# Inverse roots of q and k as one power each, another head of the loads and another static order in an eight-core attention and feed-forward kernel

## The chip, the cores and the metric

The program runs on the 8 cores of one Trainium2 chip. Each core computes 2 of the 16 sequences and exchanges nothing with the others. The metric is the device time of the slowest core, in microseconds (us). The kernel before takes 120.89 us (median of 3 runs, 120.79 to 120.97).

## The reference, cut to what matters

```python
for each sequence x of 256 tokens x 128:                       # 16 of them
    q = x @ w_dec                                              # first block, on the normed x
    s = tanh(concat(x, softmax(mask(q @ x.T)) @ x) @ w_out.T + b_out)
    for l in range(2):                                         # second block, two layers
        h = shift_token(x)                                     # half of the features one token later
        q, k, v = split(h @ wqkv[l])                           # 8 heads of 64
        q = l2norm(q) * q_scale[l];  k = l2norm(k) * k_scale[l]
        q, k = rotary_xpos(q, k)
        x = x + local_attention(8 * q, k, v) @ wo[l]           # windows of 64 and the one ahead
        h = layernorm(shift_token(x))
        a, g = split(h @ w1[l] + b1[l])
        x = x + (a * gelu(g)) @ w2[l] + b2[l]
    out = x_in + silu(x) * s                                   # both blocks read the layer norm of x_in
```

The change concerns l2norm: for each token and each of 8 heads, q and k are multiplied by 1/sqrt(sum of 64 squares). The division by the norm is done after the rotation, which doesn't change the norm's place in the result.

## The kernel before, in words

A core holds 4 tiles of 128 tokens (tile u = 0 to 3), and two layers make 8 passes, n = 0 to 7, with n = 4 layer + tile. All intermediate data stay on the chip. Each engine runs one long list of steps. A table of numbers, `ORDER`, gives each step and each of its n a rank, and `in_order` sorts the steps of one engine by rank, so the order on each engine is fixed ahead. Between engines every step waits on semaphores.

The way of one pass n through the engines is:

- PE transposes the normed tile (`x_transpose`, L984), ACT copies it shifted by one token and rounded (`token_shift`, L559 and L560, `hT_hi`), and DVE computes what the rounding left (`hT_rest`, L779, `hT_lo`). PE then makes each of q, k and v from three products (`project`, L997 to L1005): both halves of h with rounded weights, and the rounded h with the weights' remainder. ACT rounds the weights (`round_weights`, L547). The remainder is made by DVE for k and q of layer 0 (`split_first`, L769) and by POOL for the other four (`split_weights`, L454).
- ACT squares q and k (L576, L570), DVE sums the squares (L802, L788) and keeps them above 1e-24 (`q_clip` L809, `k_clip` L796). DVE multiplies q and k by the rotation's tables (L818, L819, L827, L828), and POOL adds the two parts (`q_sum` L482, `k_sum` L495).
- The inverse root is made in six instructions for each of q and k. ACT takes a logarithm (`q_ln` L596, `k_ln` L582) and an exponential of its half with the sign turned (`q_invert` L604, `k_invert` L590), and POOL betters this guess by one Newton step of four instructions of 128x8 (`newton_step`, L461 to L467). POOL multiplies the rotated q and k by it (`q_norm` L488, `k_norm` L501).
- PE transposes q and k, multiplies them (`scores`), DVE takes maxima (L835), ACT exponentials (`exps`, L637), PE transposes these and multiplies by v, then by wo. DVE adds x (L862). Layer norm, two products with gelu between them (L1185, L674, L885, L1194) and another sum end the pass. The inverse deviation of a layer norm is a sum and a power on POOL (`inverse_std`, L444 and L446).

The first block's steps (`dec_...`) stand among the first two passes. While PE has nothing to do in the first 23 us, `keep_busy` (L964) issues 50 products of zeros, 256 columns each.

ACT's functions need tables. Before, `with_tables` asks for a set by hand at the head of a step, ahead of the step's waits:

```python
def exps(n, e):
    with_tables(EXP_SET)
    if n >= 2:
        act.wait_ge(pT_ready, 2 * n - 3 + e)
    act.wait_ge(nmax_ready, 2 * n + e + 1)
```

All loads from memory are issued by SP: the first two tiles of x, the identity for the transposes, k's weights, q's weights, the rotation's tables, v's weights, and so on.

Of the kernel before, what the change touches and what calls it, by code (L numbers as in the profile page):

```python
# [8 lines left out]
ALU = mybir.AluOpType  # L9
ACT = mybir.ActivationFunctionType  # L10
AXX = mybir.AxisListType.X

CORES = 8
# [23 lines left out]
EXP_SET = "natural_log_exp_and_others"  # L37
GELU_SET = "gelu_and_others"
# [12 lines left out]
        "keep_busy": [1, 2, 3, 4, 5, 6, 7, 8, 9, 11, 12, 13, 15, 16, 17, 18, 20, 23, 26, 27, 28, 29, 30, 32, 34, 35,  # L51
        40, 41, 42, 44, 46, 47, 55, 56, 57, 59, 60, 62, 72, 73, 74, 81, 83, 98, 99, 111, 112, 113, 115, 135],
        "x_transpose": [22, 39, 92, 110, 280, 330, 403, 455],
        "k_project": [50, 101, 140, 198, 286, 337, 414, 463],
        "q_project": [48, 76, 121, 156, 290, 342, 417, 466],
        "dec_tokens": [66, 152],
        "dec_query": [64, 131],
        "v_project": [84, 106, 164, 253, 302, 372, 430, 501],
        "dec_scores": [93, 177],
        "dec_transpose": [116, 194],  # L60
        "q_transpose": [118, 160, 210, 260, 346, 393, 472, 511],
        "dec_context": [125, 207],
        "k_transpose": [136, 173, 221, 283, 361, 410, 481, 519],
        "scores": [146, 182, 230, 312, 380, 441, 490, 536],
        "p_transpose_even": [161, 201, 249, 349, 400, 476, 508, 549],
        "p_transpose_odd": [168, 217, 255, 351, 407, 478, 513, 553],
        "apply_values": [188, 240, 296, 369, 421, 493, 524, 561],
        "output": [213, 266, 333, 398, 456, 516, 545, 578],
        "shift": [223, 275, 341, 404, 468, 541, 559, 584],
        "norm_transpose": [239, 294, 356, 420, 507, 558, 585, 599],  # L70
        "up": [246, 251, 264, 300, 305, 309, 363, 366, 376, 424, 426, 437, 522, 526, 531, 562, 567, 576, 590, 592,
        602, 604, 607, 610],
        "down": [271, 317, 389, 445, 539, 587, 613, 617],
        "keep_busy_late": [566, 621, 622, 624],
        "round_weights": [31, 38, 54, 228, 232, 265],
        "token_shift": [25, 43, 97, 114, 282, 332, 408, 458],
        "k_square": [61, 109, 147, 216, 292, 344, 419, 474],
        "dxw_copy": [75, 165],
        "q_square": [52, 90, 137, 191, 297, 348, 434, 469],
        "dq_copy": [68, 148],  # L80
        "dec_masks": [70],
        "v_copy": [94, 133, 183, 279, 306, 377, 450, 532],
        "win_masks": [122],
        "dec_exps": [104, 187],
        "dpT_copy": [120, 200],
        "q_copy": [124, 167, 214, 276, 350, 405, 477, 515],
        "k_copy": [141, 178, 225, 287, 365, 416, 485, 523],
        "exps_even": [155, 193, 243, 335, 395, 461, 500, 543],
        "exps_odd": [159, 203, 247, 339, 399, 465, 506, 548],
        "p_copy_even": [169, 219, 269, 354, 411, 480, 518, 552],  # L90
        "p_copy_odd": [174, 222, 272, 357, 415, 482, 521, 557],
        "tanh": [293, 577],
        "o_copy": [208, 262, 328, 391, 438, 512, 537, 575],
        "norm_copy": [241, 298, 360, 422, 517, 560, 588, 601],
        "gelu": [257, 259, 268, 303, 310, 314, 370, 373, 382, 429, 432, 442, 525, 530, 535, 568, 571, 580, 596, 603,
        606, 609, 612, 615],
        "silu_tanh": [564, 593, 619, 626],
        "in_stats": [10, 21, 71, 77],
        "in_norm": [19, 33, 88, 103],
        "hT_rest": [36, 53, 105, 139, 285, 336, 412, 462],  # L100
        "tables": [49, 51, 176, 229],
        "k_rope": [91, 129, 157, 245, 295, 367, 423, 491],
        "k_sums": [65, 119, 166, 220, 308, 375, 433, 487],
        "k_clip": [85, 127, 171, 224, 319, 387, 439, 494],
        "q_sums": [69, 123, 162, 202, 318, 355, 446, 483],
        "dec_bias": [80, 172],
        "q_clip": [79, 128, 175, 211, 321, 358, 448, 486],
        "q_rope": [58, 108, 143, 206, 299, 359, 440, 475],
        "dec_max": [100, 184],
        "dec_inverse": [138, 196],  # L110
        "dec_add": [150, 212],
        "max_even": [151, 189, 238, 326, 388, 452, 495, 540],
        "max_odd": [154, 192, 242, 331, 392, 459, 499, 542],
        "x_add": [218, 273, 338, 402, 464, 520, 550, 583],
        "ffn_stats": [226, 281, 343, 409, 471, 547, 569, 586],
        "ffn_norm": [235, 289, 353, 418, 504, 555, 579, 597],
        "hidden": [261, 263, 270, 304, 313, 316, 374, 383, 384, 431, 436, 443, 528, 533, 538, 572, 581, 582, 598,
        605, 608, 611, 614, 616],
        "ffn_add": [278, 324, 396, 451, 544, 591, 618, 623],
        "half_answer": [546, 594, 620, 627],  # L120
        "gated_sum": [574, 600, 625, 628],
        "inverse_std": [14, 24, 78, 87, 231, 284, 347, 413, 479, 551, 573, 589],
        "split_weights": [63, 254, 267, 291],
        "k_sum": [117, 158, 195, 258, 301, 371, 427, 509],
        "k_inverse": [102, 149, 204, 248, 329, 397, 453, 502],
        "q_inverse": [95, 142, 185, 236, 334, 379, 460, 492],
        "q_sum": [67, 134, 170, 215, 307, 368, 444, 484],
        "q_norm": [107, 153, 190, 244, 340, 385, 467, 496],
        "k_norm": [126, 163, 209, 277, 352, 401, 473, 514],
        "add_b2": [274, 288, 345, 406, 470, 554, 556, 595],  # L130
        "inverse_sums": [197, 250, 311, 378, 425, 503, 527, 563],
        "norm_values": [199, 252, 315, 381, 428, 505, 529, 565],
        "o_transpose": [205, 256, 320, 386, 435, 510, 534, 570],
        "split_first": [37, 45],
        "k_ln": [89, 144, 180, 234, 322, 390, 447, 497],
        "k_invert": [96, 145, 186, 237, 325, 394, 449, 498],
        "q_ln": [82, 130, 179, 227, 323, 362, 454, 488],
        "q_invert": [86, 132, 181, 233, 327, 364, 457, 489],
# [16 lines left out]
def program(nc, x, identity, rotate, decode, late, wqkv, wo, w1, b1, w2, out):  # L155
    with ExitStack() as ctx:
# [8 lines left out]
        x_in = sb("x_in", [P, NT, D])  # L165
# [6 lines left out]
        ident = sb("ident", [P, P])  # L172
# [32 lines left out]
        warm = sb("warm", [P, 512], BF16)  # L205

# [19 lines left out]
        k_log = sb("k_log", [P, 2, HEADS])  # L226
        q_log = sb("q_log", [P, 2, HEADS])
        k_guess = sb("k_guess", [P, 2, HEADS])
        q_guess = sb("q_guess", [P, 2, HEADS])
        newton = sb("newton", [P, 2, 3, HEADS])  # L230
# [44 lines left out]
        identity_loaded = sem("identity_loaded")  # L275
# [48 lines left out]
        k_logged = sem("k_logged")  # L324
        q_logged = sem("q_logged")
        k_guessed = sem("k_guessed")
        q_guessed = sem("q_guessed")
        k_step = sem("k_step")
        q_step = sem("q_step")
# [67 lines left out]
        def _(sp):  # L397

            xt = x.rearrange("(n p) d -> p n d", p=P)

# [11 lines left out]
            sp.dma_start(x_in[:, TPS:NT, :], xt[:, TPS:NT, :]).then_inc(x_loaded[1], 16)  # L412
# [25 lines left out]
        def _(pool):  # L438
# [10 lines left out]
            def split_weights(k):  # L449


                l, i = (k + 2) // 3, WEIGHT_ORDER[(k + 2) % 3]
                pool.wait_ge(w_rounded, k + 3)
                pool.tensor_tensor(wqkv_lo[:, l, i], wqkv_sb[:, l, i], wqkv_hi[:, l, i],  # L454
                                   ALU.subtract).then_inc(w_split[1], 1)

            def newton_step(n, i, square, guess, dst, step):


                y, (a, b, c) = guess[:, n % 2], [newton[:, i, j] for j in range(3)]  # L460
                pool.tensor_tensor(a, square[:, n % 2], y, ALU.mult).then_inc(step, 1)  # L461
                pool.wait_ge(step, 3 * n + 1)
                pool.tensor_tensor(b, a, y, ALU.mult).then_inc(step, 1)
# [871 lines left out]
```

## Time and profile before

| what | value |
|---|---|
| median of 3 runs | 120.89 us |
| the profiled execution | 121.16 us |
| its span on the slowest core (core 2) | 119.4 us |
| spans of the 8 cores | 117.3 to 119.4 us |
| PE busy | 107.1 us (90%), 1132 products |
| ACT busy | 93.7 us (79%), 251 instructions |
| DVE busy | 83.1 us (70%), 229 instructions |
| POOL busy | 66.6 us (56%), 136 instructions |

The span runs from the first to the last instruction of a core. 1.8 us of the execution's time lie around it. The engines work at the same time, so the shares don't add up, and a share is a mean over stages that differ. Busy PE counts the 50 products of zeros too.

### The profile page before, as it was taken

What the parts mean: (1) busy time and instruction counts of PE and PEld (TensorE: products, weight loads), DVE (VectorE), ACT (ScalarE), POOL (GpSimd) and SP (SyncE); (2) the same over time, 40 slices, a digit from 0 to 9 for tenths busy, and PEclk for the clock granted to TensorE, in tenths of its full rate; (3) what the DMA queues carried; (4) which work ended last, traced back from release to release, by engine and by line L of the source; (5) the groups of instructions that cost most, each with busy time, mean ns of one, the idle gap of its engine ahead of it and who ended that gap; (6) DMA issues with size and microseconds to landing.
All of it is one profiled execution on the core that took longest, in us unless ns stands there. A gap on an engine that the chain in (4) does not pass through costs nothing.

```text
span 119.4 us, 3322 instructions; the slowest of 8 cores (117.3 to 119.4 us)
## 1 busy us (share of the span) xinstructions
PE 107.1 (90%) x1132; PEld 88.3 (74%) x1134; DVE 83.1 (70%) x229; ACT 93.7 (79%) x251; POOL 66.6 (56%) x136
## 2 busy tenths in 40 slices
PE   6669999999997899899899999989879899998990
PEld 4447768778797798688678797977678778787770
DVE  1366999999697764599758944996894057274782
ACT  4074779969999799769999899999949989982550
POOL 0220889989685899773785864447988100520300
PEclk9985999999999999999999999999999999999999
DMA  2699995130000000300000120000000004000001
GB/s 64 124 310 340 297 266 170 61 70 3 5 0 3 5 0 0 77 18 0 0 0 11 35 54 0 5 0 0 0 5 0 0 5 89 3 5 25 6 16 44
DMA packets 3744, 6.33 MB, mean 53 GB/s; under 512 B 542, under 2 KB 1694, under 8 KB 3728
## 3 DMA queue, kind: packets, MB, share of 16 engines
q1 hardware_dynamic: 3728, 6.12, 18.0%
q8 instruction: 9, 0.15, 0.5%
q14 instruction: 7, 0.06, 0.1%
HBM read 4.79 MB, written 0.26 MB: 42 GB/s over the span
## 4 chain that ended last, share of the span: by engine, by line
PE 54%; DVE 14%; ACT 11%; issue 8%; POOL 7%; DMA 3%; DVEq 1%; ACTq 0%; POOLq 0%
PE psum L1185 7%; PE psum L1116 6%; PE psum L1133 4%; PE psum L1095 4%; PE psum L997 3%; POOL rstd L446 3%; PE psum L1002 3%; PE psum L1124 3%; PE psum L1005 3%; DMA x_in<-in_x 3%; PE psum L1194 2%; ACT L525 2%; PE psum L1081 2%; PE psum L1048 2%; ACT pT L646 2%
## 5 line engine op out<-in xcount | busy, mean ns | idle before, releaser
L637 ACT ACTIVATE prob<-psum,nmax 128x128 f32<-128x128 f32 x64 | 17.5, 384 | 1.7 <-DVE nmax L835 1.4
L444 POOL TENSOR_SCALAR var_eps<-mean_var 128x1 f32<-128x1 f32 x12 | 2.8, 234 | 22.8 <-DVE mean_var L750 22.7
L1185 PE MATMUL psum<-hnT,w_sb 128*114 128x128 f32 (+1 forms) x96 | 14.4, 284 | 0.5 <-DVE hidT L885 0.3
L525 ACT ACT_TABLE_LOAD x10 | 12.8, 1283 | 0.9 <-PEq L1328 0.7
L1185 PEld LDWEIGHTS psum<-hnT,w_sb 128*114 128x114 f32 (+1 forms) x96 | 11.7, 177 | 2.4 <-issue 1.5
L482 POOL TENSOR_TENSOR qa<-qa,qb 128x512 f32<-128x512 f32 x8 | 10.2, 1274 | 3.6 <-DVE qb L819 3.6
L495 POOL TENSOR_TENSOR ka<-ka,kb 128x512 f32<-128x512 f32 x8 | 10.3, 1284 | 3.3 <-DVE kb L828 3.3
L997 PE MATMUL psum<-wqkv_hi,hT_hi 128*128 128x512 f32 x24 | 11.7, 489 | 0.3 <-ACT hT_hi L560 0.3
L835 DVE TENSOR_REDUCE nmax<-psum 128x4 f32<-128x512 f32 x16 | 10.3, 685 | 1.8 <-PE psum L1086 1.7
L885 DVE SCALAR_TENSOR_TENSOR hidT<-psum,b_sb,gl 114x128 f32<-114x128 f32 (+1 forms) x24 | 8.1, 348 | 4.2 <-ACT gl L674 3.9
L964 PE MATMUL psum<-warm 128*128 128x256 bf16 x50 | 9.3, 338 | 1.2 <-DVE warm L729 1.2
L674 ACT ACTIVATE gl<-psum,b_sb 114x128 f32<-114x128 f32 (+1 forms) x24 | 8.6, 366 | 2.2 <-PE psum L1185 1.2
L1002 PE MATMUL psum<-wqkv_lo,hT_hi 128*128 128x512 f32 x24 | 9.7, 404 | 0.0
L1095 PE MATMUL psum<-ident,prob 128*128 128x128 f32 x64 | 9.5, 277 | 0.1
L1117 PE MATMUL psum<-v_sb,pT 128*64 128x65 f32 x128 | 9.2, 225 | 0.0
L1133 PE MATMUL psum<-wo_sb,oT 128*128 128x128 f32 x64 | 8.8, 281 | 0.3 <-ACT oT L653 0.3
L646 ACT ACTIVATE pT<-psum 128x512 f32<-128x512 f32 x16 | 9.0, 617 | 0.2
L488 POOL TENSOR_TENSOR qa<-qa,q_rnorm 128x512 f32<-128x512 f32 x8 | 8.3, 1043 | 0.9
L501 POOL TENSOR_TENSOR ka<-ka,k_rnorm 128x512 f32<-128x512 f32 x8 | 8.3, 1042 | 0.5
L1005 PE MATMUL psum<-wqkv_hi,hT_lo 128*128 128x512 f32 x21 | 8.5, 404 | 0.0
L964 PEld LDWEIGHTS psum<-warm 128*128 128x128 bf16 x50 | 5.9, 123 | 3.5 <-DVE warm L729 1.2
L1133 PEld LDWEIGHTS psum<-wo_sb,oT 128*128 128x128 f32 x64 | 7.8, 192 | 0.8 <-ACT oT L653 0.5
(132 smaller groups left out, 314.6 us busy)
## 6 DMA issues: line engine op xcount, KB each, us to landing
wqkv_sb<-in_wqkv SPq DMA_DIRECT2D x6, 256.0 KB, 10.0
v_mid<-v_sb SPq DMA_DIRECT2D x8, 130.0 KB, 2.3
w_sb<-in_w SPq DMA_DIRECT2D x1, 682.0 KB
wo_sb<-in_wo SPq DMA_DIRECT2D x1, 512.0 KB, 10.9
late_sb<-in_late SPq DMA_DIRECT2D x1, 450.5 KB, 10.0
decode_sb<-in_decode SPq DMA_DIRECT2D x1, 448.0 KB, 7.3
rotate_sb<-in_rotate SPq DMA_DIRECT2D x1, 384.0 KB, 6.3
w_sb<-in_w SPq DMA_DIRECT2D x1, 342.0 KB
```

Source lines behind the costliest of these rows:

```text
L495: pool.tensor_tensor(ka[:, n % 2], ka[:, n % 2], kb[:, n % 2], ALU.add).then_inc(k_summed, 1)
L525: act.preload_act_table_set(name)
L637: ins = act.activation(prob[:, n % 2, e, j * P:(j + 1) * P], S[e][:, j * P:(j + 1) * P], ACT.Exp, bias=nmax[:, n % 2, e, j:j + 1])
L646: act.activation(pT[:, n % 2, e, :], S[e], ACT.Copy).then_inc(pT_copied, 1)
L835: dve.tensor_reduce(nmax[:, n % 2, e, :], S[e].rearrange("p (j k) -> p j k", j=4), AXX, ALU.max, negate=True).then_inc(nmax_ready, 1)
L964: pe.matmul(S_EVEN[:, 0:2 * P], warm[:, 0:P], warm[:, 0:2 * P], start=True, stop=True)
L997: pe.matmul(bank, hi, wqkv_hi[:, l, i], start=True, stop=False)
L1002: last = pe.matmul(bank, hi, wqkv_lo[:, l, i], start=False, stop=n == 0)
L1005: last = pe.matmul(bank, lo, wqkv_hi[:, l, i], start=False, stop=True)
L1095: ins = pe.transpose(S[e][:, c * P:(c + 1) * P], prob[:, n % 2, e, c * P:(c + 1) * P], ident[:])
L1133: ins = pe.matmul(O[:, 0:D], oT[:, n % 2, c, :], wo_sb[:, l, c, :], start=c == 0, stop=c == NCH - 1)
L1185: ins = pe.matmul(bank[0:H, cols], w1_sb[:, l, f], hnT[:, n % 2], start=True, stop=True)
```

## The change

The diff, with the table of ranks cut to a few lines (all ranks are new):

```diff
 ORDER = {
-        "keep_busy": [1, 2, 3, 4, 5, 6, 7, 8, 9, 11, 12, 13, 15, 16, 17, 18, 20, 23, 26, 27, 28, 29, 30, 32, 34, 35,
...
-        "split_weights": [63, 254, 267, 291],
-        "split_first": [37, 45],
+        "exp_table": [230],
+        "split_weights": [217, 277, 290],
+        "split_first": [42, 53, 97],
...
-        x_in = sb("x_in", [P, NT, D])
+        x_in = sb("x_in", [P, NT + 1, D])
+        ident = x_in[:, TPS, :]
...
-            sp.dma_start(x_in[:, 0:TPS, :], xt[:, 0:TPS, :]).then_inc(x_loaded[0], 16)
-            sp.dma_start(ident[:], identity).then_inc(identity_loaded, 16)
-            load_wqkv(0)
+            sp.dma_start(x_in[:, 0:TPS + 1, :], x[:, 0:TPS + 1, :]).then_inc(x_loaded[0], 16)
+            sp.dma_start(rotate_sb[:], rotate).then_inc(rotate_loaded, 16)
             load_wqkv(1)
-            sp.dma_start(rotate_sb[:], rotate).then_inc(rotate_loaded, 16)
             load_wqkv(2)
...
             def k_inverse(n):
 
-                pool.wait_ge(k_guessed, n + 1)
-                newton_step(n, 0, k_ssq_c, k_guess, k_rnorm, k_step).then_inc(k_rnorm_ready, 1)
+                pool.wait_ge(k_ssq_ready, n + 1)
+                pool.tensor_tensor(k_rnorm[:, n % NT, :], k_ssq_c[:, n % 2], minus_half[:],
+                                   ALU.pow).then_inc(k_rnorm_ready, 1)
...
-            with_tables(EXP_SET)
+            act.dma_start(wqkv_sb[:, 0, 1], wqkv[0][:, INNER:2 * INNER]).then_inc(wqkv_loaded[0], 16)
...
             def exps(n, e):
 
-                with_tables(EXP_SET)
                 if n >= 2:
...
+            def exp_table(_):
+
+                act.wait_ge(filled, 1)
+                act.activation(act_set[:, 1:2], act_set[:, 0:1], ACT.Exp)
```

`q_inverse` changes as `k_inverse` does. `newton_step`, `k_ln`, `k_invert`, `q_ln`, `q_invert` and every call of `with_tables` are gone, and the compiler places the loads of ACT's tables. The two sets were one with logarithm and exponential and one with gelu and tanh. The remainder of v's weights of layer 0 moves from POOL to DVE (`split_first` has three items). x lies in memory with its rows grouped by partition and the identity between the second and third tile, so that one load of 192 KB brings two tiles and the identity. `keep_busy` has 62 products instead of 50.

The head of the loads, on SP and on ACT. First before:

```order
L405 DMA x_in<-in_x 128x2x128
L406 DMA ident<-in_identity 128x128
L403 DMA wqkv_sb<-in_wqkv 128x512 x2
L409 DMA rotate_sb<-in_rotate 128x768
L403 DMA wqkv_sb<-in_wqkv 128x512
```

Then the change, SP's rows:

```order
L390 DMA x_in<-in_x 128x384
L391 DMA rotate_sb<-in_rotate 128x768
L387 DMA wqkv_sb<-in_wqkv 128x512 x2
L394 DMA decode_sb<-in_decode 128x896
L395 DMA x_in<-in_x 128x256
```

The rotation's tables stand ahead of q's weights now. k's weights are gone from SP and are ACT's first instruction, ahead of its first table load.

POOL around the inverse roots of pass 0 (`ka`, `kb`, `qa`, `qb` are the rotated parts, `q_rnorm` and `k_rnorm` the inverse roots). Before:

```order
L454 TENSOR_TENSOR wqkv_lo<-wqkv_sb,wqkv_hi 128x512 [waits w_rounded]
L482 TENSOR_TENSOR qa<-qa,qb 128x512 [waits qab_ready]
...
L461 TENSOR_TENSOR newton<-q_ssq_c,q_guess 128x8 [waits q_guessed]
L463 TENSOR_TENSOR newton<-newton,q_guess 128x8 [waits q_step]
L465 TENSOR_SCALAR newton<-newton 128x8 [waits q_step]
L467 TENSOR_TENSOR q_rnorm<-newton,q_guess 128x8 [waits q_step]
...
L488 TENSOR_TENSOR qa<-qa,q_rnorm 128x512 [waits q_rnorm_ready,q_summed]
L495 TENSOR_TENSOR ka<-ka,kb 128x512 [waits kab_ready]
L501 TENSOR_TENSOR ka<-ka,k_rnorm 128x512 [waits k_rnorm_ready,k_summed]
```

And in the change:

```order
L468 TENSOR_TENSOR ka<-ka,kb 128x512 [waits kab_ready]
L455 TENSOR_TENSOR qa<-qa,qb 128x512 [waits qab_ready]
...
L449 TENSOR_TENSOR q_rnorm<-q_ssq_c,minus_half 128x8 [waits q_ssq_ready]
L443 TENSOR_TENSOR k_rnorm<-k_ssq_c,minus_half 128x8 [waits k_ssq_ready]
L461 TENSOR_TENSOR qa<-qa,q_rnorm 128x512 [waits q_rnorm_ready,q_summed]
L474 TENSOR_TENSOR ka<-ka,k_rnorm 128x512 [waits k_rnorm_ready,k_summed]
```

The sum of k moved ahead of both inverses, v's remainder is gone from POOL, and each inverse is one instruction that waits for DVE alone.

ACT around the exponentials of the last pass (`gl` is gelu's result, `prob` the exponentials). Before:

```order
L674 ACTIVATE gl<-psum,b_sb 113x128 [waits up_ready,hid_ready]
L653 ACTIVATE oT<-psum 128x512 [waits y_ready,o_ready]
L525 ACT_TABLE_LOAD
L637 ACTIVATE prob<-psum,nmax 128x128 [waits nmax_ready,pT_ready]
```

And in the change:

```order
L589 ACTIVATE oT<-psum 128x512 [waits y_ready,o_ready]
L609 ACTIVATE gl<-psum,b_sb 113x128 [waits up_ready,hid_ready]
L573 ACT_TABLE_LOAD [waits nmax_ready]
L573 ACTIVATE prob<-psum,nmax 128x128 [waits pT_ready]
```

The load itself now carries the wait for the maxima. It is so at 4 loads ahead of exponentials, and at 5 ahead of gelu, where the load waits for the product (`up_ready`). There are 10 loads before and 10 in the change.

## Rows read from the trace of the kernel before

**Rows 1.** Busy time by stretch, core 2: stretch, its length, then engines, clock, DMA

```profile
core 2: us, PE busy (x) PEld busy (x) DVE busy (x) ACT busy (x) POOL busy (x), PEclk, DMA share, GB/s
13.00:30.00 17.00, 16.58 (x128) 12.90 (x126) 16.55 (x44) 14.19 (x46) 15.59 (x30) 1.00 0.45 134
55.00:80.00 25.00, 24.32 (x300) 20.58 (x290) 18.86 (x48) 23.78 (x58) 14.14 (x30) 1.00 0.05 13
80.00:105.00 25.00, 22.54 (x289) 19.03 (x288) 14.19 (x38) 22.16 (x58) 12.87 (x30) 1.00 0.06 13
```

**Rows 2.** The chain that ended last, core 2: start, us, what

```profile
0.73 3.01 DMA x_in<-in_x
...
3.75 0.29 DVE stats L758
...
12.43 1.28 POOL wqkv_lo L454
13.71 1.24 POOL qa L482
```

**Rows 3.** Spans of cores 0 and 4

```profile
core 0: 117.3 us, clock 1.000
...
core 4: 119.0 us, clock 1.000
```

**Rows 4.** Timeline of PE, cores 0 and 4 in turn: the first tile's transpose

```profile
4.82 0.48 PE L984 MATMUL psum<-ident,xn 128*128 128x128 f32 x1
...
5.68 0.48 PE L984 MATMUL psum<-ident,xn 128*128 128x128 f32 x1 [0.69 <-DVE xn L753]
```

**Rows 5.** Loads, core 2: issue on SP, median KB and landing, landings of wqkv_sb

```profile
1.21 0.45 SPq L406 DMA_DIRECT2D ident<-in_identity  x1
1.72 0.90 SPq L403 DMA_DIRECT2D wqkv_sb<-in_wqkv  x2
...
ident<-in_identity SPq DMA_DIRECT2D x1, 64.0 KB, 3.5
...
DMA to landing us min/median/max: 4.6/10.0/13.8
```

**Rows 6.** Timelines of PE and DVE, core 2: first zeros; remainders of two weights

```profile
1.18 3.68 PE L964 MATMUL psum<-warm 128*128 128x256 bf16 x17 [1.18 <-DVE warm L729]
...
8.08 1.39 DVE L769 TENSOR_TENSOR wqkv_lo<-wqkv_sb,wqkv_hi 128x512 fp32r<-128x512 f32 x2
```

**Rows 7.** Groups of POOL by shape: count, busy us, mean ns

```profile
L495 POOL TENSOR_TENSOR ka<-ka,kb 128x512 f32<-128x512 f32 x8 | 10.3, 1284 | 3.3 <-DVE kb L828 3.3
...
L446 POOL TENSOR_TENSOR rstd<-var_eps,minus_half 128x1 f32<-128x1 f32 x12 | 6.8, 569 | 1.0
...
L461 POOL TENSOR_TENSOR newton<-q_ssq_c,q_guess 128x8 f32<-128x8 f32 x8 | 1.6, 204 | 0.7 <-ACT q_guess L604 0.6
```

**Rows 8.** Timeline of POOL: first instructions of q's and k's Newton step, pass 0

```profile
16.61 0.20 POOL L461 TENSOR_TENSOR newton<-q_ssq_c,q_guess 128x8 f32<-128x8 f32 x1
...
17.62 0.20 POOL L461 TENSOR_TENSOR newton<-k_ssq_c,k_guess 128x8 f32<-128x8 f32 x1
```

**Rows 9.** Timeline of ACT: k's logarithm in passes 6 and 7

```profile
79.97 0.21 ACT L582 ACTIVATE k_log<-k_ssq_c 128x8 f32<-128x8 f32 x1
80.21 0.21 ACT L590 ACTIVATE k_guess<-k_log 128x8 f32<-128x8 f32 x1
80.33 0.58 ACT L612 ACTIVATE v_sb<-psum 128x512 f32<-128x512 f32 x1
...
88.54 0.21 ACT L582 ACTIVATE k_log<-k_ssq_c 128x8 f32<-128x8 f32 x1 [1.39 <-DVE k_ssq_c L796]
```

**Rows 10.** Timeline of ACT, DVE and PE around two table loads

```profile
98.51 1.28 ACT L525 ACT_TABLE_LOAD   x1
99.13 1.29 DVE L835 TENSOR_REDUCE nmax<-psum 128x4 f32<-128x512 f32 x2 [0.93 <-PE psum L1086]
99.92 2.17 ACT L637 ACTIVATE prob<-psum,nmax 128x128 f32<-128x128 f32 x8
...
75.00 1.28 ACT L525 ACT_TABLE_LOAD   x1
75.50 1.13 PE L1185 MATMUL psum<-hnT,w_sb 128*114 128x128 f32 x8
76.30 0.80 ACT L674 ACTIVATE gl<-psum,b_sb 114x128 f32<-114x128 f32 x2
```

More of the change, by code:

```diff
@@ L59 @@
[L59 to L76, printed above, removed]
@@ L89 @@
[L89 to L97, printed above, removed]
@@ L108 @@
[L108 to L117, printed above, removed]
@@ new lines @@
+        "k_project": [44, 90, 140, 223, 285, 345, 407, 469],
+        "q_project": [56, 87, 146, 171, 286, 342, 396, 454],
+        "dec_tokens": [73, 155],
+        "dec_query": [72, 153],
+        "v_project": [102, 115, 159, 257, 327, 390, 450, 504],
+        "dec_scores": [98, 178],
+        "dec_transpose": [119, 195],
+        "q_transpose": [126, 163, 199, 252, 339, 384, 437, 492],
+        "dec_context": [128, 202],
+        "k_transpose": [135, 176, 218, 280, 350, 403, 464, 502],
+        "scores": [149, 188, 227, 302, 361, 421, 478, 509],
@@ new lines @@
+        "o_copy": [201, 258, 310, 374, 433, 495, 519, 560],
+        "norm_copy": [240, 295, 348, 408, 475, 541, 554, 584],
+        "gelu": [256, 262, 267, 304, 313, 316, 366, 367, 377, 425, 426, 436, 508, 511, 520, 550, 558, 563, 566, 581,
+        586, 590, 593, 596],
+        "silu_tanh": [539, 576, 600, 607],
+        "in_stats": [10, 13, 76, 83],
+        "in_norm": [21, 26, 94, 116],
+        "hT_rest": [36, 74, 117, 143, 283, 338, 392, 451],
+        "tables": [45, 47, 194, 261],
+        "k_rope": [58, 127, 152, 249, 321, 380, 440, 477],
@@ new lines @@
+        "x_add": [214, 272, 320, 386, 446, 503, 525, 567],
+        "ffn_stats": [221, 279, 326, 395, 453, 529, 544, 571],
+        "ffn_norm": [229, 288, 336, 402, 466, 535, 548, 579],
+        "hidden": [259, 265, 269, 305, 317, 319, 368, 369, 378, 427, 429, 438, 514, 515, 522, 556, 561, 565, 575,
+        585, 588, 592, 595, 597],
+        "ffn_add": [276, 329, 383, 443, 533, 574, 599, 604],
+        "half_answer": [537, 577, 601, 608],
+        "gated_sum": [542, 582, 606, 609],
+        "inverse_std": [15, 20, 86, 91, 225, 284, 330, 397, 456, 532, 546, 573],
@@ L152, in in_order, with program @@
     return [(steps[name], item) for _, name, item in sorted(every)]
-def program(nc, x, identity, rotate, decode, late, wqkv, wo, w1, b1, w2, out):
+def program(nc, x, rotate, decode, late, wqkv, wo, w1, b1, w2, out):
     with ExitStack() as ctx:
@@ L723, in _ @@
                     "dpT_copy": dpT_copy, "dxw_copy": dxw_copy, "tanh": tanh,
+                    "exp_table": exp_table,
                     "silu_tanh": silu_tanh}):
@@ L1315 @@
     arrays = {
-        "identity": parts["identity"],
         "rotate": np.concatenate([parts[k] for k in ROTATE], axis=1),
@@ L1326 @@
     arrays = {f"in_{k}": np.ascontiguousarray(v) for k, v in arrays.items()}
-    x = np.ascontiguousarray(g["L0_attn_hidden_states"].reshape(CORES, SEQS * SEQ, D))
+    x = g["L0_attn_hidden_states"].reshape(CORES, NT, P, D).transpose(0, 2, 1, 3)
+    ident = np.broadcast_to(parts["identity"][None, :, None, :], (CORES, P, 1, P))
+    x = np.ascontiguousarray(np.concatenate([x[:, :, :TPS], ident, x[:, :, TPS:]], axis=2), dtype=np.float32)
     nc = bacc.Bacc("TRN2", target_bir_lowering=False, num_devices=CORES)
```

206 lines of the change are left out of this document (78 added, 128 removed).

## The prediction

> **What bounds the kernel now.** I read the busy times by stretch first, then the chain of waits, then the timelines at the places that the change touches. By stretch [rows 1], three things are to be seen. From 13 to 30 us DVE (16.55 of 17 us) and POOL (15.59) are full, and PE is kept full only by products of zeros; here passes 0 and 1 make their q and k, and what lengthens DVE's or POOL's list lengthens the way. From 55 to 80 us PE (24.32 of 25) and ACT (23.78) are both full. From 80 to 105 us neither is (22.54 and 22.16), so engines wait for each other. The chain [rows 2] begins with the load of x, which lands at 3.74 us, 3.01 us after its issue at 0.73, and then goes through DVE's statistics, v's remainder on POOL (12.43) and q's sum behind it (13.71). The start is carried to the end: core 4 makes its first transpose 0.86 us later than core 0 (5.68 against 4.82) [rows 4], and its span is 1.7 us longer at the same clock [rows 3].
>
> The sum is made against the profiled execution: 121.16 us, of which 119.4 are the span and 1.8 lie around it. The median of the runs, 120.89, is 0.27 lower. A measurement of this kernel can tell a change of some 0.2% (0.24 us) from none.
>
> **The first loads.** Two loads on SP become one of 192 KB, and k's 256 KB are issued by ACT at the same time, not third on SP at 1.72 us [rows 5]. The statistics of tile 0 now wait for the identity too, which before landed 3.5 us after its issue at 1.21, at 4.7, 0.97 after x. One issue of 0.45 us is saved, so I take x at 4.2: **+0.5 us**. The lower end is 0 (x as now). The upper is the landing of k's weights: the shortest way of the six, 4.6 us from 1.72, gives 6.3, where x, identity and k's weights were all there, hence +2.5. The price is on the chain in full.
>
> **The head's order.** Both statistics of the first load now come before both norms, so tile 1's norm needn't wait for tile 0's and is some 0.9 us earlier. K's products are made before q's. Against this DVE gets v's remainder, 1.39 us for two, so 0.7 us [rows 6], in its full stretch. Both lie on DVE's list; I take **0**, between -0.9 and +0.7. The 12 added products of zeros cost 0.22 us each at the slow clock (3.68 us for 17 [rows 6]), but 14 of the 62 stand between the first transpose and k's first product, where PE waits for the rounded weights: **0**, at most +1.0 where the clock is still slow there. The step `exp_table` gets no load of its own and is one tiny instruction on ACT: 0.
>
> **The power on POOL.** A Newton step holds POOL for 1.01 us (16.61 to 17.62 [rows 8]; its four instructions take 0.2 us each). No row shows a power of 128x8. One of 128x1 takes 0.57 us, a product of 128x8 0.20 [rows 7]. The low end is 0.58: sums of 512 columns take 1.28 us, 2.1 ns a column, and seven more columns at that rate are nothing. The high end lets every column cost what the first does beyond a product, 0.37 us, and gives 0.20 + 8 x 0.37 = 3.1. I take 1.5 us, a little above the geometric middle (1.3), because one column of a power already costs nearly three times eight columns of products, so it is the power and not the instruction that costs. That is 0.5 us more for each of 16. Three passes follow each other before the feed-forward steps give POOL pauses: 6 x 0.5 = 3.0 us more, less 1.3 for v's remainder, which leaves POOL, and k's sum of pass 0 now fills a time in which POOL waited. I count a third of the 1.7 left: **+0.5 us**. At 0.58 the same working gives -1.2, at 3.1 four inverses of passes 0 and 1 stand in a row in the scores' way: 4 x 2.1 - 1.3 = +7.1.
>
> **The relief of ACT.** 32 instructions go. They take 0.21 us each, but the next one starts 0.12 to 0.24 us later [rows 9], 0.17 in the middle. Layer 0's lie where ACT is not full (14.19 of 17 us [rows 1]) and are off the path. Layer 1's 16 give 2.7 us, and with them goes the wait of 1.39 us in which ACT's list stood behind k's logarithm of pass 7 [rows 9]. PE stays full beside half of it, so I take half of 4.1: **-2.1 us**, between -4.1 and 0.
>
> **The table loads behind the waits.** The number stays at 10, each 1.28 us. Before, a load stood ahead of its step's waits, and ran while the data were made. At 98.51 it ran beside the maxima, and the exponentials began at 99.92, 0.14 after the first maxima (half of 1.29 us from 99.13) were there [rows 10]. With the wait on the load they begin at 99.78 + 1.28, 1.15 us later. At 75.00 the load ran until the first products of the feed-forward step; these are there at some 76.1, and gelu would begin at 77.4 instead of 76.30: 1.1 [rows 10]. There are six such places: 0.7, 0.7, 0.8 and 1.15 us before exponentials, 1.1 and 1.1 before gelu, in all 5.6. At the other three the data were early. Behind the late load ACT's whole list waits, and PE for it. The new order can put other work between, so I take half: **+2.8 us**, between 0 and 5.6. Late next are the transposes of the probabilities on PE.
>
> **The sum**: 0.5 + 0 + 0.5 - 2.1 + 2.8 = +1.7 us, 122.9 against the profiled execution's 121.16, and **122.6 us** against the median. Its own range, with the middle halves of the bounds, is 121.2 to 124.6.
>
> **The rivals.**
>
> 1. *ACT's relief counts in full and the loads are hidden* (faster). The new order has other work of ACT ahead of some loads, so that the data are there when their turn comes, and ACT, which is full from 55 to 80 us, gives back all of its 4.1 us: 0.5 + 0.5 - 4.1 = -3.1, **117.8**. For it speaks that ACT and PE are full together, so that a shorter ACT lets PE close its gaps; against it that PE's own work allows at most 3.1 us of gaps from 55 to 105 us [rows 1]. It decides from the point at which less than 1.1 us of the 5.6 of loads ends a wait.
>
> 2. *The power costs hardly more for eight columns than for one* (no change). By the sums' 2.1 ns a column it takes 0.58 us, POOL's stretch shortens, and 0.5 - 1.2 - 2.1 + 2.8 = 0: **120.9**. Against it: the first column's 0.37 us is 170 times the sums' rate. The Trainium skill has such a rule in the GPSIMD Engine Reference, Performance versus the Vector engine: a software loop with some 2.6 cycles for each element of a partition. The sums' row agrees with it; for a power no row here shows it.
>
> 3. *k's weights hold up x* (slower still). They move at the same time on the same engines, and x lands at 6.3: +2.5 in place of +0.5, **124.6**. For it speaks the start's way to the end [rows 3, 4]; against it that x's request goes out no later than k's. The Trainium skill, Trainium Kernel Development and Optimization, Key Constraints, says that loads from several issuing engines share the same 16 DMA engines and interleave, and that only time of issue is saved, which speaks against this part of the change.
>
> 4. *The power costs 3.1 us* (slower by far). POOL then works 10.8 us for each pass where DVE works about 7, and the scores of pass 1 wait: 0.5 + 7.1 - 2.1 + 2.8 = +8.3, **129.2**.
>
> **How the numbers follow.** Forecast 0.45, rival 1 0.25, rival 2 0.12, rival 3 0.11, rival 4 0.07. ACT's part and the loads' part are of like size and opposite sign, so the forecast's side is its weak point. The range **117.8 to 126.0** leaves out rival 4 and half of rival 1's spread, some 0.2. Faster by over 0.2%: rival 1 and half of rival 2, 0.31. Within 0.2%: the rest of rival 2 and an edge of the forecast, 0.09. Slower: 0.60.
>
> **What would show it.** Right would be: powers of 128x8 near 1.5 us on POOL; x's first statistics near 4.2 us on most cores; ACT idle ahead of table loads, with DVE's maxima or PE's products named as what ended it, some 1 us at several places; no idle of ACT behind k_ssq_c. Rival 1 would show loads that follow ACT's work with no idle time, rival 2 a power under 0.7 us, rival 3 statistics after 5.5 us, rival 4 POOL without idle time to 40 us. The forecast fails if the maxima and products are there before the loads' turn, or if the power's price is far from 1.5.

## The result and the profile after

The changed kernel takes **125.64 us** (median of 4 runs, 123.96 to 126.22); the kernel before takes 120.93 beside it. The ratio is **1.031, 95% interval 1.0231 to 1.039**. The ratio leaves two disturbed runs out, which is why it is nearer than the medians to no change. The forecast was 122.6.

The profiled execution, at 126.22 the longest of the four, has a span of 124.3 us. The spans of its cores lie further apart than before, where cores 0 and 4 stood at 117.3 and 119.0 [rows 3]:

```profile
core 1: 120.3 us, clock 1.000
...
core 5: 124.3 us, clock 1.000
```

The chain of core 5 (start, length, what) answers to [rows 2]:

```profile
0.73 5.47 DMA x_in<-in_x
...
6.22 0.29 DVE stats L696
...
8.26 0.47 PE psum L922
8.74 2.99 PE psum L902 x14
11.72 0.43 PE psum L930
...
14.05 0.24 PE psum L930
...
16.79 1.27 POOL qa L455
...
19.76 2.05 POOL q_rnorm L449
21.81 0.05 POOL k_rnorm L443
21.86 1.53 issue
23.40 1.04 POOL qa L461
```

Three things are new. The load of x takes 5.47 us in place of 3.01. Fourteen products of zeros (L902) hold PE for 2.99 us between the first transpose and k's first product. Later POOL's two powers stand ahead of q's product with its inverse root: the stretch named issue, from 21.86, is the rest of k's power. The chain takes the zeros at their steps; PE's own rows, in experiment 5, have them a little longer.

POOL's groups by shape (count, busy us, mean ns), to be held against the Newton step of four times 0.2 us [rows 7, 8]:

```profile
L449 POOL TENSOR_TENSOR q_rnorm<-q_ssq_c,minus_half 128x8 f32<-128x8 f32 x8 | 13.6, 1699 | 3.2 <-DVE q_ssq_c L747 3.2
L443 POOL TENSOR_TENSOR k_rnorm<-k_ssq_c,minus_half 128x8 f32<-128x8 f32 x8 | 13.1, 1639 | 0.0
```

ACT's groups: exponentials and table loads, with the idle time ahead of them:

```profile
L573 ACT ACTIVATE prob<-psum,nmax 128x128 f32<-128x128 f32 x64 | 17.8, 376 | 4.0 <-DVE nmax L773 3.9
L609 ACT ACT_TABLE_LOAD x5 | 6.4, 1283 | 0.4 <-PE psum L1118 0.3
L573 ACT ACT_TABLE_LOAD x4 | 5.1, 1283 | 0.1
```

Nine table loads have 0.5 us of idle time ahead of them in all. The forecast expected some 1 us at several places. The busy times by stretch, core 5 [rows 1]:

```profile
core 5: us, PE busy (x) PEld busy (x) DVE busy (x) ACT busy (x) POOL busy (x), PEclk, DMA share, GB/s
...
30.00:55.00 25.00, 24.39 (x275) 20.53 (x274) 18.24 (x48) 22.75 (x62) 23.90 (x24) 1.00 0.06 13
55.00:80.00 25.00, 24.11 (x285) 20.52 (x285) 19.51 (x49) 21.48 (x51) 20.13 (x20) 1.00 0.06 13
```

From 55 to 80 us ACT is no longer full (21.48 of 25, before 23.78), but PE is as full as before and POOL has gone from 14.14 to 20.13.

**A split that every trace allows.** On each core three numbers add up to the span: X, the start of the first statistics; from X to the first exponentials; from there to the end. The last is the same on all eight cores within 0.3 us in every trace below but that of experiment 11 (1.45), so it shows what happens behind the head without the scatter of the loads. The mean of X repeats less well between traces: 3.01 to 3.21 with x and k's weights loaded as before, 4.52 to 4.88 with the changed head. Means over the eight cores of each profiled execution, in us, and the time of the runs:

```
kernel                          X (latest)    X to exps   exps to end   ratio to before
before                          3.16 (3.75)   21.43       93.62         1
changed                         4.88 (6.22)   23.00       94.01         1.031  [1.0231, 1.039]
1  k's weights by SP            3.68 (4.17)   23.00       94.00         1.0195 [1.0162, 1.0228]
2  x alone                      4.12 (4.53)   23.05       94.01         1.0248 [1.0201, 1.0296]
3  head's loads of before       3.16 (3.52)   23.26       94.00         1.0144 [1.0116, 1.0171]
4  tables ahead                 4.85 (5.92)   23.10       94.01         1.0279 [1.0224, 1.0335]
5  50 zeros                     4.52 (5.36)   23.50       94.02         1.0376 [1.0347, 1.0405]
6  powers as products           3.01 (3.21)   22.99       94.55         1.0226 [1.019, 1.0262]
8  power in before              3.21 (3.81)   22.45       99.63         1.063  [1.0596, 1.0664]
9  head's loads in before       4.60 (5.39)   21.66       93.68         1.023  [1.0185, 1.0275]
10 statistics first in before   3.15 (3.49)   21.07       93.65         0.9994 [0.9968, 1.002]
11 power, tables behind waits   3.21 (3.50)   22.35       103.22        1.0907 [1.0852, 1.0962]
12 relief undone                3.02 (3.26)   22.83       94.79         1.0231 [1.0192, 1.027]
```

On the slowest cores of the two profiles (core 2 before, core 5 after) the 4.9 us between the spans split into 2.47 (x: 3.75 to 6.22), 2.03 (to the exponentials: 21.99 to 24.02) and 0.40 (to the end).

### The profile page after: what moved, and what is told of

Read it like the earlier page. It is cut to its first block, busy times and chain, and to the rows that moved or that the text cites. A ratio compares the mean times of both kernels' runs of the same rounds, so it can differ in the third digit from the quotient of the medians.

```text
span 124.3 us, 3257 instructions; the slowest of 8 cores (120.2 to 124.3 us)
## 1 busy us (share of the span) xinstructions
PE 109.9 (88%) x1146; PEld 89.5 (72%) x1146; DVE 84.1 (68%) x231; ACT 89.0 (72%) x220; POOL 79.3 (64%) x87
## 4 chain that ended last, share of the span: by engine, by line
PE 54%; ACT 15%; DVE 10%; issue 7%; POOL 6%; DMA 4%; DVEq 1%; ACTq 0%; POOLq 0%
ACT prob L573 5%; PE psum L1118 5%; PE psum L1028 4%; DMA x_in<-in_x 4%; PE psum L930 4%; PE psum L1066 4%; PE psum L902 4%; PE psum L935 4%; PE psum L938 3%; PE psum L981 3%; DVE nmax L773 3%; PE psum L1049 2%; PE psum L1050 2%; PE psum L973 2%; PE psum L1127 2%
## 5 line engine op out<-in xcount | busy, mean ns | idle before, releaser
L449 POOL TENSOR_TENSOR q_rnorm<-q_ssq_c,minus_half 128x8 f32<-128x8 f32 x8 | 13.6, 1699 | 3.2 <-DVE q_ssq_c L747 3.2
L443 POOL TENSOR_TENSOR k_rnorm<-k_ssq_c,minus_half 128x8 f32<-128x8 f32 x8 | 13.1, 1639 | 0.0
L902 PE MATMUL psum<-warm 128*128 128x256 bf16 x62 | 12.0, 354 | 1.2 <-DVE warm L666 1.2
L902 PEld LDWEIGHTS psum<-warm 128*128 128x128 bf16 x62 | 7.6, 127 | 4.4 <-DVE warm L666 1.2
L483 POOL TENSOR_TENSOR x_res<-x_att,late_sb 128x128 f32<-128x128 f32 x8 | 3.3, 411 | 10.7 <-DVE x_att L800 10.7
L1028 PE MATMUL psum<-x_in,prob 128*128 128x128 f32 x64 | 9.4, 276 | 0.4 <-ACT prob L573 0.3
```

The costliest lines, as they stand in the source:

```text
L443: pool.tensor_tensor(k_rnorm[:, n % NT, :], k_ssq_c[:, n % 2], minus_half[:], ALU.pow).then_inc(k_rnorm_ready, 1)
L449: pool.tensor_tensor(q_rnorm[:, n % NT, :], q_ssq_c[:, n % 2], minus_half[:], ALU.pow).then_inc(q_rnorm_ready, 1)
L902: pe.matmul(S_EVEN[:, 0:2 * P], warm[:, 0:P], warm[:, 0:2 * P], start=True, stop=True)
L1028: ins = pe.transpose(S[e][:, c * P:(c + 1) * P], prob[:, n % 2, e, c * P:(c + 1) * P], ident)
```

## The experiments

**1 to 3: the loads at the head.** Three kernels undo one part or both:

```diff
 # 1
-            act.dma_start(wqkv_sb[:, 0, 1], wqkv[0][:, INNER:2 * INNER]).then_inc(wqkv_loaded[0], 16)
             sp.dma_start(x_in[:, 0:TPS + 1, :], x[:, 0:TPS + 1, :]).then_inc(x_loaded[0], 16)
+            load_wqkv(0)
             sp.dma_start(rotate_sb[:], rotate).then_inc(rotate_loaded, 16)
 # 2
-            sp.dma_start(x_in[:, 0:TPS + 1, :], x[:, 0:TPS + 1, :]).then_inc(x_loaded[0], 16)
+            sp.dma_start(x_in[:, 0:TPS, :], x[:, 0:TPS, :]).then_inc(x_loaded[0], 16)
+            sp.dma_start(ident, x[:, TPS, :]).then_inc(identity_loaded, 16)
```

The third has both edits. The rotation's tables stay ahead of q's weights in all three, as in the change.

> The changed kernel, but k's weights are issued by SP behind the merged load of x and the identity, and ACT issues no load. Theory (k's weights, issued at the same time, hold up x): the first statistics stand at 4.0 to 4.4 us on all eight cores instead of 4.05 to 6.22, and the time falls by 1.5 to 3 us, to 122.6 to 124.1. Rival (the merged load is late by its own size): the statistics stay near 6 us on some cores, and the time stays at 125 to 126.

> The changed kernel, but the identity is a load of its own behind x on SP, as before; k's weights are still issued by ACT. Theory (k's weights hold up x): x alone is still late on some cores, at 4.5 us or more, and the time falls by less than 1 us. Rival (size of the merged load): statistics at 2.8 to 3.7 us on all cores as before the change, and the time falls by 2 us or more, to 123.6 or less.

> The changed kernel with both parts of the head's loads undone: x alone, the identity alone, k's weights third on SP. Theory (the loads at the head are most of the loss): statistics at 2.8 to 3.7 us on all cores, and the time is 121 to 122.5. Rival (the power or the table loads are most of it): the time stays above 123.5 although x is as early as before.

Measured: 123.59, 123.76 and 122.87 us, beside 120.97 of the kernel before. With k's weights on SP the latest x is there at 4.17, not at 6.22. With x alone but k's weights on ACT it is there at 4.53. The latest core of each, DVE's timeline, first of the kernel 1:

```profile
4.17 0.29 DVE L696 BATCH_NORM_STATS2 stats<-x_in 128x6 f32<-128x128 f32 x1 [2.70 <-DMA x_in<-in_x]
```

and of kernel 2:

```profile
4.53 0.29 DVE L698 BATCH_NORM_STATS2 stats<-x_in 128x6 f32<-128x128 f32 x1 [3.05 <-DMA x_in<-in_x]
```

By the means of X, k's weights at the same time cost x 0.96 us (4.12 against 3.16) and the larger load 0.52 (3.68 against 3.16); together they cost 1.72, and 2.7 on the latest core. Neither pure theory holds: both parts count, k's weights for more. Undoing both takes the ratio from 1.031 to 1.0144, so these two parts cost some 2.0 us here; 122.87 lies between what theory and rival had named. What is left, 1.44%, lies behind x: 23.26 against 21.43 us to the exponentials.

Not all of that need be the new order. ACT, kernel 3, core 0, rounds k's weights at 6.79 and then stands still for q's:

```profile
9.48 0.63 ACT L514 ACTIVATE wqkv_hi<-wqkv_sb 128x512 fp32r<-128x512 f32 x1 [2.06 <-DMA wqkv_sb<-in_wqkv]
```

On the eight cores of kernel 3 this wait is 1.62 to 2.46 us. In the kernel before, where q's weights are asked for ahead of the rotation's tables, it is under 0.3 on four cores and 0.42 to 1.31 on the others. So with x early the next load is late, one that these kernels (and 6, 7 and 12) leave as the change has it. How much of the 1.44% it makes was not tried.

**9: the head's loads alone, the rotation's place with them, in the kernel before** (the order and the Newton step stay).

```diff
-            sp.dma_start(x_in[:, 0:TPS, :], xt[:, 0:TPS, :]).then_inc(x_loaded[0], 16)
-            sp.dma_start(ident[:], identity).then_inc(identity_loaded, 16)
-            load_wqkv(0)
+            sp.dma_start(x_in[:, 0:TPS + 1, :], x[:, 0:TPS + 1, :]).then_inc(x_loaded[0], 16)
+            sp.dma_start(rotate_sb[:], rotate).then_inc(rotate_loaded, 16)
             load_wqkv(1)
-            sp.dma_start(rotate_sb[:], rotate).then_inc(rotate_loaded, 16)
...
+            act.dma_start(wqkv_sb[:, 0, 1], wqkv[0][:, INNER:2 * INNER]).then_inc(wqkv_loaded[0], 16)
```

> The kernel before with the change's head of loads alone: x and the identity in one load, k's weights issued by ACT, rotate second on SP. If the loads cost what they cost in the changed kernel (1.031 against 1.0144 of the kernel before with both undone), 1.012 to 1.02 of the kernel before, 122.3 to 123.4. The prediction's +0.5: 121.4. The first statistics at 4 to 6 us instead of 2.8 to 3.75.

123.11 us beside 120.07, a ratio of 1.023: 2.8 us, more than expected even from experiments 1 to 3, and past the prediction's upper end of 2.5. By experiments 3 and 9 the head's loads cost 2.0 to 2.8 us.

**4 and 11: table loads ahead of or behind the waits.** Kernel 4 is the changed one with this in each step that needs a table (kernel 11 takes it out of the kernel of experiment 8, below):

```diff
             def exps(n, e):
+                with_tables(EXP_SET)
                 if n >= 2:
                     act.wait_ge(pT_ready, 2 * n - 3 + e)
```

> The changed kernel, but ACT's tables are loaded by hand ahead of each step's waits, as before the change. Theory of the prediction (loads behind waits cost 2.8 us of the path): the time falls to about 123. Rival (the data are there before the loads' turn; in the trace of the changed kernel nine of ten loads start without idle time of ACT ahead of them): the time falls by less than 0.5 us, to 125 or more.

> The kernel before with a power on POOL (1.063 of the kernel before), but ACT's tables no longer loaded by hand ahead of the waits: each load stands right before the first instruction that needs it, behind that step's waits. The prediction's term, worked out in the order of before: 2.8 us more, up to 5.6, so 1.086 (1.063 to 1.11). Theory (as in the changed order, where loading ahead gave nothing, the data are there before the load's turn): within 0.5 us, 1.06 to 1.067.

In the changed order loading ahead gives nothing that can be told: 94.01 us behind the exponentials either way, and ratios of 1.0279 and 1.031 with intervals that overlap. In the order of before the same edit the other way costs 3.59 us behind the exponentials (103.22 against 99.63), and the ratio goes from 1.063 to 1.0907, by 2.8% of the kernel before or 3.3 us. The groups of kernel 11 (core 4, its slowest; core 0 has 3.1 us in place of the first 4.4) show the idle time that the changed kernel lacks:

```profile
L624 ACT ACT_TABLE_LOAD x5 | 6.4, 1283 | 4.4 <-PE psum L1132 4.4
L588 ACT ACT_TABLE_LOAD x4 | 5.1, 1283 | 1.5 <-DVE nmax L782 1.4
```

and its timeline of ACT one place of it, where exponentials that need the table wait for maxima first and for the load then:

```profile
105.24 0.60 ACT L604 ACTIVATE oT<-psum 128x512 f32<-128x512 f32 x1
107.25 1.28 ACT L588 ACT_TABLE_LOAD   x1 [1.41 <-DVE nmax L782]
108.55 2.17 ACT L588 ACTIVATE prob<-psum,nmax 128x128 f32<-128x128 f32 x8
```

In the changed kernel a copy and a gelu of ACT stand in that place, and the load follows them without a gap:

```profile
102.79 0.37 ACT L609 ACTIVATE gl<-psum,b_sb 113x128 f32<-113x128 f32 x1
103.17 1.28 ACT L573 ACT_TABLE_LOAD   x1
```

So the price was real, and the new order hides all of it. The 3.3 us are not the whole price in the order of before: three loads ahead of exponentials stand late in kernel 8 already (experiment 8).

**12: the relief of ACT, undone.**

```diff
                 act.activation(k_sq[:, n % 2], heads(K), ACT.Square).then_inc(k_squared, 1)
+                small(4 * n)
...
+            def small(i):
+                act.wait_ge(filled, 1)
+                for j in (i, i + 1):
+                    act.activation(spare[:, j, :], minus_half[:], ACT.Square)
```

(and the same behind q's square).

> The changed kernel with the head's loads of before (1.0144 of the kernel before), and 32 small instructions of 128x8 put back on ACT, two behind each square of k and of q, with no wait of their own. The prediction's term (relief of ACT -2.1): 1.03 or more. Theory (in the new order PE's list, not ACT's, carries the chain from 30 us on, so that the relief is worth little): 1.014 to 1.019.

The 32 instructions are there:

```profile
L536 ACT ACTIVATE spare<-minus_half 128x8 f32<-128x8 f32 x32 | 5.1, 218 | 0.0
```

They cost 0.79 us behind the exponentials (94.79 against 94.00), and the way from x to the exponentials is no longer (22.83 against 23.26); the medians are 123.05 and 122.87. The ratios differ by more, 0.9%, but the kernel before took 120.07 us beside this kernel and 120.97 beside kernel 3. So the 32 instructions are worth between 0.2 and 1.0 us in this order, not 2.1, and not nothing either. They have no waits of their own, so what the wait behind k's logarithm would cost in this order is not shown.

**8: the power and the relief of ACT, in the kernel before.** Logarithms, exponentials of their halves and Newton steps go, one power each comes in; the order and the loads from memory stay.

```diff
-                newton_step(n, 0, k_ssq_c, k_guess, k_rnorm, k_step).then_inc(k_rnorm_ready, 1)
+                pool.tensor_tensor(k_rnorm[:, n % NT, :], k_ssq_c[:, n % 2], minus_half[:],
+                                   ALU.pow).then_inc(k_rnorm_ready, 1)
```

> The kernel before with one edit: the logarithms and exponentials on ACT and the Newton steps on POOL give way to one power each on POOL, in the order and with the loads of before; tables are still loaded ahead of the waits. The prediction's terms (power +0.5, relief of ACT -2.1): 119.3. Theory (the power's price on POOL in passes 0 and 1 is on the path, the relief of ACT gives little): 122.0 to 123.5.

128.14 us beside 120.36, a ratio of 1.063: far over both theories. One microsecond is lost before the first exponentials and six behind them, all through the span. What PE waited for (total us, times, longest):

```profile
PE psum L1002 <- POOL qa L478: 3.1, 4, 1.0
...
PE psum L1010 <- POOL ka L491: 1.5, 4, 0.6
```

In the kernel before PE waited for POOL once:

```profile
PE psum L1048 <- POOL ka L501: 0.3, 1, 0.3
```

So a power of 1.65 us stands in POOL's line where a Newton step of 1.01 stood, and the transposes of q and k on PE wait for the products behind it. From DVE's clip of q's sums to POOL's product with q's inverse root it takes 0.5 to 2.4 us longer than in the kernel before, in every one of the eight passes (core 3 here, core 2 there), also where POOL has pauses.

The edit moves something else too. Before, three of the table loads were asked for by k's logarithms, and ran before DVE's maxima were there; without logarithms the exponentials ask for them. ACT in pass 4 of the kernel before:

```profile
54.98 1.28 ACT L525 ACT_TABLE_LOAD   x1
...
58.18 2.17 ACT L637 ACTIVATE prob<-psum,nmax 128x128 f32<-128x128 f32 x8
```

and of kernel 8:

```profile
60.94 1.28 ACT L515 ACT_TABLE_LOAD   x1
62.24 2.18 ACT L599 ACTIVATE prob<-psum,nmax 128x128 f32<-128x128 f32 x8
```

The maxima begin at 56.95 and 59.73, so the exponentials come 1.23 us behind their start before and 2.51 in kernel 8. It is so in passes 4, 5 and 6, some 1.3 us each, 3.8 in all if every one counts, and two of the three loads are on kernel 8's chain. The six microseconds are therefore the power's and these loads' together; no run here parts them.

**6: the powers made cheap in the new order** (x and k's weights as in kernel 3; the same for q). This kernel leaves out the inverse root.

```diff
                 pool.tensor_tensor(k_rnorm[:, n % NT, :], k_ssq_c[:, n % 2], minus_half[:],
-                                   ALU.pow).then_inc(k_rnorm_ready, 1)
+                                   ALU.mult).then_inc(k_rnorm_ready, 1)
```

> The changed kernel with the head's loads of before (122.87), and each of the 16 powers of 128x8 on POOL replaced by a product of the same shape, so that q and k are scaled by another number than the inverse root (the output is not the reference's). Theory (POOL's list of passes 0 and 1 sets when the first scores come; it has four powers of 1.63 to 2.05 us in a row of sums and products): the first exponentials come 2.5 us or more earlier, and the time falls by 2 to 4 us, to 118.9 to 120.9. Rival (the new order or PE's own list sets it): less than 0.8 us.

123.15 us, no faster than the 122.87 with the powers. The first exponentials come 0.27 us earlier behind x, not 2.5, and the rest is 0.55 longer, for a reason that stays open. The theory that the powers in POOL's list carry this order falls. POOL now waits (us in total, times, longest):

```profile
POOL ka L471 <- DVE kb L768: 13.3, 4, 5.8
...
POOL qa L458 <- DVE qb L759: 7.2, 5, 2.0
```

against 7.5 and 1.3 us in experiment 3. The order puts the same DVE and PE work ahead of the first scores whether the power is dear or cheap. That it was laid out around a power's length would explain it, but no run shows that.

**7: the Newton step back, in the new order** (x and k's weights as in kernel 3; the steps' code is that of the kernel before).

```diff
+for i in "kq":
+    ORDER[i + "_ln"] = [r + 3.5 for r in ORDER[i + "_clip"]]
+    ORDER[i + "_invert"] = [r + 3.5 + 1 for r in ORDER[i + "_clip"]]
```

> The changed kernel with the head's loads of before (122.87), and the inverse roots made as before: logarithm and exponential on ACT, one Newton step of four instructions on POOL, tables loaded ahead of the waits; the rest of the new order stays. Theory (the power costs POOL 2.95 us more than Newton in passes 0 and 1, and ACT's relief is worth nothing behind them): 120.6 to 121.6. The prediction's terms (power +0.5, relief of ACT -2.1, loads behind waits +2.8): with all three undone 122.87 less 1.2, 121.7; with the loads found to be worth nothing, 124.5.

143.84 us: inconclusive, since the ranks that I gave the logarithms fall between gelu steps, and each changes the table:

```profile
L528 ACT ACT_TABLE_LOAD x20 | 25.7, 1283 | 1.1 <-PEq L1334 0.7
```

Twenty loads in place of ten. Only the head tells something: 23.04 us from x to the first exponentials, as with the powers. That agrees with experiment 6 that the inverse roots don't set this stretch in the new order.

**5: 50 products of zeros.** Twelve of the 14 between the first transpose (rank 24) and k's first product (44) go from the table.

```diff
-        "keep_busy": [... 19, 22, 23, 25, 28, 29, 30, 31, 32, 33, 35, 37, 38, 39, 40, 41, 43, 49, ...
+        "keep_busy": [... 19, 22, 23, 25, 43, 49, ...
```

> The changed kernel without 12 of the 14 products of zeros that stand on PE between the first tile's transpose and k's first product (50 in all, as before). Theory (on cores where x is late PE has idled, the zeros run at the slow rate, 14 in 2.99 us on core 5 against 1.69 on core 1, and k's first product waits for them): k's first product comes 1.2 to 1.6 us earlier on the late cores, hardly earlier on the others, and the time falls by 0.8 to 1.6 us, to 124.0 to 124.8. Rival (the prediction's 0: k's first product waits for the rounded weights anyway): within 0.4 us of 125.6. Second rival (with fewer products PE's clock is lower for longer): up to 1 us slower.

124.97 us beside 120.36, a ratio of 1.0376; no gain. The changed kernel's PE, cores 1 and 5 in turn (in brackets how long it had waited):

```profile
6.18 0.33 PE L922 MATMUL psum<-x_in,xn 128*128 128x128 f32 x1 [0.98 <-DVE xn L691]
6.34 1.69 PE L902 MATMUL psum<-warm 128*128 128x256 bf16 x14
...
8.26 0.47 PE L922 MATMUL psum<-x_in,xn 128*128 128x128 f32 x1 [3.07 <-DVE xn L691]
8.53 3.19 PE L902 MATMUL psum<-warm 128*128 128x256 bf16 x14
```

Where PE waited 3.07 us for x, the same 14 products take nearly twice as long. Five of the eight cores show the 3.19 us: the four on which x is latest, and core 2, where it was there at 4.08. Without twelve of them k's product starts earlier, but PE waits again, and its products stay slow for longer. Core 7 of kernel 5, timeline of PE:

```profile
7.40 0.33 PE L920 MATMUL psum<-x_in,xn 128*128 128x128 f32 x1 [2.24 <-DVE xn L689]
7.56 0.38 PE L900 MATMUL psum<-warm 128*128 128x256 bf16 x2
9.19 0.79 PE L928 MATMUL psum<-wqkv_hi,hT_hi 128*128 128x512 f32 x1 [1.24 <-ACT wqkv_hi L510]
```

and its busy times by stretch (the number behind POOL's is the granted clock):

```profile
10.00:12.00 2.00, 2.00 (x9) 1.42 (x9) 1.89 (x7) 1.04 (x4) 0.00 (x0) 0.50 0.77 234
12.00:14.00 2.00, 2.00 (x8) 1.20 (x8) 0.84 (x2) 0.78 (x3) 1.08 (x1) 0.50 1.02 328
```

A clock of 0.50, 1.2 of 2.4 GHz, for 4 us. X to k's square falls from 6.07 to 5.59 us, to q's square it rises from 7.54 to 8.04 (means of the eight cores). The zeros on the way cost time and save it further on; the mechanism that this experiment's second rival named is there too.

**10: one part of the head's order alone**, in the kernel before: the statistics of tile 1 right behind those of tile 0.

```diff
-        "in_stats": [10, 21, 71, 77],
+        "in_stats": [10, 10.5, 71, 77],
-        "inverse_std": [14, 24, ...
+        "inverse_std": [14, 14.5, ...
```

> The kernel before with one part of the head's new order alone: the statistics of tile 1 right behind those of tile 0 on DVE, and both reciprocal deviations in a row on POOL. The prediction's lower bound of that part, tile 1's norm 0.9 us earlier, would give up to 0.9 us, 120.0; theory (DVE's list is full behind it and nothing waits for tile 1 so early): within 0.3 us of the kernel before.

The trace gains 0.36 us to the exponentials (21.07 against 21.43), the runs nothing that can be told (0.9994, 0.9968 to 1.002). No version here beats the kernel before.

## Why the prediction was right or wrong

The sign was right, and the time lies in the range given, but outside the forecast's own range (121.2 to 124.6), and several steps missed.

- **The first loads, +0.5: the step that failed most.** It took x at 4.2, by the issue saved and one more landing. Measured were 4.05 to 6.22 in the changed kernel, and a price of 2.0 to 2.8 us (experiments 3 and 9). That is the upper end that the prediction had worked out from k's landing. The argument against rival 3, that x's request goes out no later than k's, was wrong: going out at the same time doesn't keep x's bytes ahead. The Trainium skill, Trainium Kernel Development and Optimization, Key Constraints, says that such loads interleave on the same engines; experiment 2 agrees, with x 0.96 us later when only k's weights move beside it. By the mark set for rival 3, statistics after 5.5 us, two of eight cores show it (6.11 and 6.22) and a third nearly (5.40).
- **The power, +0.5.** The size was near: 1.64 to 1.70 us, taken as 1.5. What it does was not. "I count a third" stood on POOL's pauses from pass 3 on; in experiment 8 q's product comes later in every pass, pauses or not. Together with the relief of ACT, and with the three table loads that move with the logarithms, it costs 7.5 us in the order of before, against 0.5 - 2.1 forecast; the power's own share is open. That this is near the +7.1 kept for a power of 3.1 us is chance. In the new order a cheap instruction in the power's place gains nothing (experiment 6). What experiment 3 leaves, 1.44% or 1.7 us, holds power, order, relief, table loads and the rotation's place, where the terms without the first loads gave 1.2. That the two lie so near is luck: the table loads' +2.8 was 0.0, and the instructions of the relief gave less than half of -2.1.
- **The relief of ACT, -2.1.** Too large: 0.2 to 1.0 us for the instructions in the new order (experiment 12; the wait counted with them was not tried). PE is busy 24.11 of 25 us from 55 to 80, so a shorter ACT has few gaps to close.
- **The table loads, +2.8.** Of the right size in the order it was worked out in (3.3 us with a power in place, experiment 11, and some more within experiment 8) and 0.0 in the new one (experiment 4). The sentence that the new order can put other work between was to count in full. Rival 1 had this half right; its other half, 4.1 us from ACT, fell.
- **The zeros, 0.** On five of eight cores they run slowly and stand in the way, as the bound of +1.0 said, but taking them out moves the loss to q's products (experiment 5): the 0 stands, for a reason that the prediction had not named.
- **The head's order, 0.** Its one part tried alone gives 0.36 us in the trace and nothing in the time. The new order as a whole takes 1.6 us longer from x to the exponentials even with the powers cheap; which of its moves does that was not taken apart. One candidate is a load: the rotation's tables ahead of q's weights, for which the prediction has no term. Kernel 6 too waits 1.27 to 1.61 us for q's weights.
- Rival 2 fell with the measured power, 1.7 us in place of 0.58. The Trainium skill, GPSIMD Engine Reference, Performance versus the Vector engine, gives some 2.6 cycles for an element, at its 1.2 GHz 2.2 ns by estimate. The sums' 2.1 ns a column agrees with that; a power of 128x8, at some 0.15 us for each column beyond the first, does not. Rival 4 fell by its condition, a power of 3.1 us.

## What to carry to other kernels

The first load that a kernel waits for should move alone: another engine's queue doesn't make bytes that move beside it free, and the latest of eight cores pays most. When it is early, look for the load that is waited for next. A price read in one static order need not hold in another: table loads behind the waits cost 3.3 us in one order and nothing in the other, so a term taken from the old order's rows is not yet a term of the new one. An edit that takes out an instruction can also move what it asked for, here three table loads. Split the span at an event that all cores share; what stands behind it repeated to 0.3 us in most traces here, and shows in one trace what the medians blur.

## What the runs showed of the hardware

The granted clock of a short stretch can read 1.00 where products run at little over half their rate. Core 5 of the changed kernel, busy times by stretch; in the chain above k's first product holds 0.43 us there, and q's 0.24 from 14.05 on:

```profile
11.00:13.00 2.00, 2.00 (x8) 1.42 (x7) 1.46 (x6) 0.00 (x0) 0.00 (x0) 1.00 1.04 329
```

A power of 128x8 on POOL takes 1.64 to 1.70 us (means of two groups; 2.05 the first), where one of 128x1 takes 0.57: some 0.15 us for each further column.

In experiment 6 a norm of 128x128 on DVE took 1.12 us, not 0.34, when it began together with a product of 128x512 on POOL and ended just behind it (POOL's row, then DVE's):

```profile
18.09 1.04 POOL L477 TENSOR_TENSOR ka<-ka,k_rnorm 128x512 f32<-128x512 f32 x1
...
18.09 1.12 DVE L693 TENSOR_SCALAR xn<-x_in,mean_var,rstd 128x128 f32<-128x128 f32 x1
```

In experiment 3 the same norm took 0.34 us in the middle of a power:

```profile
18.43 1.64 POOL L446 TENSOR_TENSOR k_rnorm<-k_ssq_c,minus_half 128x8 f32<-128x8 f32 x1
...
18.99 0.34 DVE L693 TENSOR_SCALAR xn<-x_in,mean_var,rstd 128x128 f32<-128x128 f32 x1
```

The Trainium skill, SBUF — State Buffer, Who interferes with whom, says that a DVE instruction in a mode with two ports, which a `tensor_scalar` like this norm can enter, and a GpSimd one contend: the first to issue holds the ports for its whole length, and the other is blocked. No row here shows the mode. The norm beside the product agrees with that; the norm within the power doesn't.
